# Turning the rounded intermediate rows of a decoder layer's feed-forward: one transposing transfer per tile, in place of TensorE transposes and ScalarE copies

## The chip, the cores and the metric

One core of one Trainium2 chip. The metric is the device time of one execution in microseconds. A core has engines with instruction streams of their own: TensorE (PE, with its weight loads as PEld), VectorE (DVE), ScalarE (ACT), GpSimd (POOL) and SyncE (SP), which here issues nearly all DMA transfers (SPq in the rows).

## The reference, cut to what matters

A decoder layer over 16 x 112 = 1792 tokens of width 1024: self-attention, cross-attention, and a feed-forward with simulated integer rounding. Only the last is touched:

```python
def fake_quant(t, axis):
    s = jnp.maximum(jnp.max(jnp.abs(t), axis=axis, keepdims=True) / 127.0, 1e-08)
    return jnp.clip(jnp.round(t / s), -128.0, 127.0) * s

def qlinear(x, w):                       # x: tokens x in, w: out x in
    return jnp.einsum('bsh,oh->bso', fake_quant(x, -1), fake_quant(w, 1))

gate, up = qlinear(x, w_gate), qlinear(x, w_up)     # 1024 -> 2752
h = jax.nn.silu(gate) * up
return qlinear(h, w_down)                           # 2752 -> 1024
```

The second rounding needs the largest value of each row of `h`, so all 2752 columns of a token must be there before one of them can be rounded.

## The kernel before

The program runs in five blocks one after the other: projections, self-attention, its output projection, cross-attention fused with its output projection, and the feed-forward (`ffn_block`, from line 2071). The integer weights (held as bf16) and their scales are made ready in the earlier blocks and lie in memory.

The feed-forward goes over 14 tiles of 128 tokens (`TILES`), unrolled. A tile's place in the double buffers is `At(half, i)`, `at.t` its number; a `Signal` holds one semaphore per buffer. The intermediate width 2752 is cut into 6 chunks (`CHUNKS`), five of 512 columns and one of 192, and, for the second product, into 22 blocks of 128 (`ROWS`; the last one padded with zeros, 2816 columns in all).

What each engine does for a tile:

- PE, `inner` (lines 2176 to 2185, the product itself in line 2058): for each chunk 8 matmuls for gate and 8 for up into `f_gate_acc` and `f_up_acc`. The first two chunks of tile 0 are done in the block before (`AHEAD`).
- DVE: multiplies each chunk by its scales (`f_gated`, `f_upped`, lines 2286 and 2287), takes the largest value of each row of `h` (line 2261), and then, once per tile, shifts the whole row by the scale's inverse and a rounding constant (line 2301) and writes the integers as bf16 into `whole` (line 2305). Last it adds the tile before to the residual (`finish`, lines 2269 and 2272).
- ACT applies silu to a chunk (line 2228); POOL multiplies gate and up into `h` (line 2251).
- PE, `turn` (line 2196): `whole` has tokens on the partitions, and the second product needs the 2752 columns there. So each of the 22 blocks of 128 x 128 is transposed on PE against an identity into PSUM (`f_turned`), in three pieces of 8, 8 and 6 blocks, and ACT copies each piece to `hT` in SBUF (`take`, line 2237).
- PE, `down` (line 2208): 2 x 22 matmuls of `hT` with the down weights into `f_acc`.
- SP: stores tile at-1 when it is finished (line 2155), loads `xq` for tile at+2 (line 2130) and `x` for tile at+1 (line 2133).

The order on PE is written out by hand. For tile `at` it is: inner chunk 0, the last piece (6 blocks) of the turning of tile at-1, inner chunks 1 to 5, `down(at-1)`, then the first two pieces (16 blocks) of the turning of tile `at`. So the transposes of a tile stand between the products of two others:

```python
def body(at, first, last):
    inner(at, range(AHEAD if at.t < 2 else 0, CHUNKS), None if first else at - 1)
    if first:
        inner(at + 1, range(AHEAD))
    else:
        down(at - 1)
    turn(at, range(PIECES if last else PIECES - 1))
```

After the last tile only `down(13)` is left on PE, and DVE finishes it in two halves (`finish_halves`, lines 2315 and 2317), each stored by a transfer of its own. There is one `whole` and one `hT`.

Of the kernel before, what the change touches and what calls it, by code (L numbers as in the profile page):

```python
# [12 lines left out]
BF16 = mybir.dt.bfloat16  # L13
U8 = mybir.dt.uint8
ALU = mybir.AluOpType
ACT = mybir.ActivationFunctionType
# [3 lines left out]
P = 128  # L20
# [11 lines left out]
ROWS = -(-INTER // P)  # L32
INNER = ROWS * P
TOK = B * S
TILES = TOK // P
KC = D // P
# [799 lines left out]
def part_of(at, n, j):  # L836

    return At(at.half * n + (at.i * n + j) // 2, (at.i * n + j) % 2)
# [1143 lines left out]
CHUNKS = -(-ROWS // CHUNK_ROWS)  # L1982
EARLY = 1
AHEAD = 2
# [86 lines left out]
def ffn_block(nc, sem, xqT, x, weights, down_rows, out, consts):  # L2071


    with ExitStack() as ctx:
# [2 lines left out]
        psum("f_ahead", [P, 2 * 2, HALF])  # L2077
        x_scale = weights.x_scale
        gate_scale, up_scale = (mem(f"f_{name}_scale", [P, INTER - AHEAD * HALF], F32) for name in ("gate", "up"))
        ident = mem("f_ident16", [P, P], BF16)  # L2080
        downT = mem("f_down", [P, KC, ROWS, P], BF16)
        down_scale = mem("f_down_scale", [P, D], F32)
        xq = [weights.xq, mem("f_xq1", [P, KC, P], BF16)]
# [7 lines left out]
        most = [mem(f"f_most{i}", [P, CHUNKS + 3], F32) for i in range(2)]  # L2091
        gate_acc, up_acc = weights.gate_acc, weights.up_acc
        acc = psum("f_acc", [P, 2, HALF])
        turned = [psum(f"f_turned{i}", [P, KC, P], BF16) for i in range(2)]
        pieces = [list(range(b, min(b + KC, ROWS))) for b in range(0, ROWS, KC)]
        PIECES = len(pieces)

        widths, chunk = CHUNK_WIDTHS, chunk_of
        pad_done = sem("f_pad_done")

        fixed_in = sem("f_fixed_in")
        inner_in = weights.inner_in
        scale_in = weights.scale_in + [sem(f"f_scale_in{c}") for c in range(AHEAD, CHUNKS)]
        down_in = sem("f_down_in")
# [10 lines left out]
        inverse_done = Signal(sem, "f_h_inverse")  # L2115
        shifted = Signal(sem, "f_shifted")
        whole_done = Signal(sem, "f_whole_done")
        turn_done = Signal(sem, "f_turn")
        turn_taken = Signal(sem, "f_turn_taken")
        down_done = Signal(sem, "f_down", per=2)  # L2120
        half_scaled, half_added = sem("f_half_scaled"), sem("f_half_added")
        y_done = Signal(sem, "f_y_done")
# [5 lines left out]
        def _(sp):  # L2128
# [7 lines left out]
                for dst, row in ((gate_scale, 0), (up_scale, ROWS)):  # L2136
                    weights.load_scale(sp, dst, (c - AHEAD) * HALF, row, c, scale_in[c])
            load_xq(At(0, 1))
            sp.dma_start(ident[:, :], consts["ident16"]).then_inc(fixed_in, 16)
            src = weights.scale_rows[2 * ROWS:2 * ROWS + KC, :].rearrange("r n -> (r n)").rearrange("(o n) -> o n", o=1)  # L2140
            sp.dma_start(down_scale[:, :], src.to_broadcast([P, D])).then_inc(down_scale_in, 16)
            for n in range(2):
# [5 lines left out]
                sp.wait_ge(weights.sum_stored[i], 16 * (TILES // 2))  # L2148
            sp.wait_ge(weights.xq_stored, 16 * TILES)

            def body(at, first, last):
                if not first:

                    sp.wait_ge(out_done[at - 1], out_done.count(at - 1))
                    sp.dma_start(out[ds((at - 1).t * P, P), :], xin[(at - 1).i][:, :]).then_inc(stored[at - 1], 16)
                if not (isinstance(at.half, int) and at.half == TILES // 2 - 1):

                    sp.wait_ge(up_done[part_of(at, CHUNKS, CHUNKS - 1)], up_done.count(part_of(at, CHUNKS, CHUNKS - 1)))
                    sp.wait_ge(silu_done[part_of(at, CHUNKS, CHUNKS - 1)], silu_done.count(part_of(at, CHUNKS, CHUNKS - 1)))
                    load_xq(at + 2)  # L2160
                if not first and not last:
                    sp.wait_ge(stored[at - 1], stored.count(at - 1))
                    load_x(at + 1)
# [8 lines left out]

        @block.tensor
        def _(pe):
            def inner(at, chunks, behind=None):
                pe.wait_ge(xq_in[at], xq_in.count(at))
                for c in chunks:
                    u = part_of(at, CHUNKS, c)
                    if at.t == 0:
                        pe.wait_ge(inner_in[c], 16)  # L2180

                    pe.wait_ge(up_done[u - 2], up_done.count(u - 2))
                    weights.multiply(pe, xq[at.i], u, c)
                    if behind is not None and c == chunks[0]:
                        turn(behind, [PIECES - 1])

            def turn(at, numbers):
                pe.wait_ge(whole_done[at], whole_done.count(at))
                if at.t == 0 and numbers[0] == 0:
                    pe.wait_ge(fixed_in, 16)  # L2190
                    pe.wait_ge(pad_done, 1)
                for n in numbers:
                    piece, u = pieces[n], part_of(at, PIECES, n)
                    pe.wait_ge(turn_taken[u - 2], turn_taken.count(u - 2))
                    for k in piece:
                        ins = pe.transpose(turned[u.i][:, k % KC, :], whole[:, k * P:(k + 1) * P], ident[:, :])  # L2196
                    ins.then_inc(turn_done[u], 1)

            def down(at):
                for n in range(PIECES - 2, PIECES):  # L2200
                    pe.wait_ge(turn_taken[part_of(at, PIECES, n)], turn_taken.count(part_of(at, PIECES, n)))
                if isinstance(at.half, int) and at.t == 0:
                    pe.wait_ge(down_in, 32)

                pe.wait_ge(y_done[at - 1], y_done.count(at - 1))
                for n in range(2):
                    for k in range(ROWS):
                        ins = pe.matmul(acc[:, n, :], hT[:, k, :], downT[:, 4 * n:4 * n + 4, k, :], start=k == 0, stop=k == ROWS - 1)  # L2208
                    ins.then_inc(down_done[at], 1)

            def body(at, first, last):
                inner(at, range(AHEAD if at.t < 2 else 0, CHUNKS), None if first else at - 1)
                if first:
                    inner(at + 1, range(AHEAD))
                else:
                    down(at - 1)
                turn(at, range(PIECES if last else PIECES - 1))
            straight(pe, TILES, body)
            down(At(TILES // 2 - 1, 1))

        @block.scalar
        def _(act):
            def body(at, first, last):
                act.wait_ge(xq_in[at], xq_in.count(at))
                for c in range(CHUNKS):
                    u = part_of(at, CHUNKS, c)
                    act.wait_ge(gate_done[u], gate_done.count(u))
                    act.activation(gated[u.i][:, 0:widths[c]], gated[u.i][:, 0:widths[c]], ACT.Silu, scale=x_scale[:, at.t:at.t + 1]).then_inc(silu_done[u], 1)  # L2228
                    if not first and c == (AHEAD if at.t == 1 else 0):
                        take(at - 1, PIECES - 1)  # L2230
                for n in range(PIECES if last else PIECES - 1):
                    take(at, n)

            def take(at, n):
                piece, u = pieces[n], part_of(at, PIECES, n)
                act.wait_ge(turn_done[u], turn_done.count(u))
                act.activation(hT[:, piece[0]:piece[-1] + 1, :], turned[u.i][:, 0:len(piece), :], ACT.Copy).then_inc(turn_taken[u], 1)  # L2237

            straight(act, TILES, body)

# [14 lines left out]
        def _(dve):  # L2255
# [18 lines left out]
            def body(at, first, last):  # L2274
# [26 lines left out]
                dve.tensor_scalar(h[:, :], h[:, :], m[:, CHUNKS + 2:CHUNKS + 3], ROUND, ALU.mult, ALU.add).then_inc(shifted[at], 1)  # L2301
                dve.wait_ge(shifted[at], shifted.count(at))

                dve.wait_ge(turn_done[part_of(at - 1, PIECES, PIECES - 1)], turn_done.count(part_of(at - 1, PIECES, PIECES - 1)))
                dve.tensor_scalar(whole[:, 0:INTER], h[:, :], ROUND, QMAX, ALU.subtract, ALU.min).then_inc(whole_done[at], 1)
                if not first:
                    finish(at - 1)
# [123 lines left out]
```

## Time and profile before

| | us |
|---|---|
| median of 3 runs | 2343.64 (2342.97 to 2344.5) |
| profiled execution, its own time | 2345.64 |
| its span, first to last instruction | 2343.9 |
| mean granted TensorE clock | 0.988 of full speed |

| engine | busy us | share of the span |
|---|---|---|
| PE | 2277.3 | 97% |
| PEld | 1774.7 | 76% |
| DVE | 1489.7 | 64% |
| ACT | 1167.6 | 50% |
| POOL | 875.1 | 37% |

The profile is of one execution. Times in its rows are microseconds from the start of the span, durations in ns where they say so. PE's matmuls are pipelined, so the durations of neighbouring ones overlap; the distance from start to start is what one takes of the engine. A bracket at the end of a timeline row is how long the engine was idle before it, and who ended the idle time. The feed-forward block begins near 1927 us.

### The profile page before, as it was taken

What the parts mean: (1) busy time and instruction counts of PE and PEld (TensorE: products, weight loads), DVE (VectorE), ACT (ScalarE), POOL (GpSimd) and SP (SyncE); (2) the same over time, 40 slices, a digit from 0 to 9 for tenths busy, and PEclk for the clock granted to TensorE, in tenths of its full rate; (3) what the DMA queues carried; (4) which work ended last, traced back from release to release, by engine and by line L of the source; (5) the groups of instructions that cost most, each with busy time, mean ns of one, the idle gap of its engine ahead of it and who ended that gap; (6) DMA issues with size and microseconds to landing.
All of it is one profiled execution on the core that took longest, in us unless ns stands there. A gap on an engine that the chain in (4) does not pass through costs nothing. (4 is left out here: it accounts for less than half of the span.)

```text
span 2343.9 us, 44184 instructions
## 1 busy us (share of the span) xinstructions
PE 2277.3 (97%) x16157; PEld 1774.7 (76%) x16157; DVE 1489.7 (64%) x3769; ACT 1167.6 (50%) x3136; POOL 875.1 (37%) x890
## 2 busy tenths in 40 slices
PE   7999999999999999989999989999999989999998
PEld 6888888877888888869999967888788865555554
DVE  6987885326555665654333269888988856555554
ACT  3544544335556555552111169888888842222221
POOL 3566774213333333310000047656665622222221
PEclk9999999999999999999999979999999999999999
DMA  6767666574444444363333654545544474111110
GB/s 249 237 243 243 251 225 240 202 247 138 145 148 150 156 156 156 112 237 117 120 114 90 160 157 112 138 119 126 160 124 116 109 255 167 46 45 46 46 45 37
DMA packets 184951, 350.70 MB, mean 150 GB/s; under 512 B 74077, under 2 KB 121745, under 8 KB 181553
## 3 DMA queue, kind: packets, MB, share of 16 engines
q1 hardware_dynamic: 179392, 329.77, 44.4%
q10 hardware_dynamic: 5345, 18.12, 2.1%
q8 instruction: 130, 2.13, 0.4%
q14 instruction: 84, 0.69, 0.1%
HBM read 234.97 MB, written 112.86 MB: 148 GB/s over the span
## 5 line engine op out<-in xcount | busy, mean ns | idle before, releaser
L1699 ACT ACTIVATE x_prob<-x_prob,x_least 112x375 f32<-112x375 f32 x512 | 309.1, 607 | 45.2 <-DVE x_least L1781 43.8
L1761 POOL TENSOR_TENSOR x_prob<-x_prob,x_inverse 112x375 f32<-112x375 f32 x128 | 110.6, 864 | 538.7 <-DVE x_inverse L1786 538.7
L1781 DVE CUSTOM_DVE_ANT_0 x_prob<-x_score,x_hide 112x375 f32<-112x375 f32 x512 | 272.7, 543 | 41.8 <-issue 39.0
L1907 PEld LDWEIGHTS x_turned_p<-x_ident,x_prob 112*125 112x125 f32 x1536 | 245.1, 192 | 53.8 <-issue 12.6
L138 PE MATMUL a_acc<-a_w_high,a_x_high 128*128 128x512 f32 x672 | 267.6, 398 | 6.4 <-DVE a_w_rest L214 6.4
L962 ACT ACTIVATE s_prob<-s_biased,s_least 112x112 f32<-112x112 f32 x512 | 193.2, 379 | 154.2 <-DVE s_least L1069 151.8
L1907 PE MATMUL x_turned_p<-x_ident,x_prob 112*125 112x112 f32 x1536 | 253.5, 274 | 14.7 <-ACT x_probT L1693 8.4
L140 PE MATMUL a_acc<-a_w_high,a_x_rest 128*128 128x512 f32 x672 | 263.2, 392 | 0.0
L139 PE MATMUL a_acc<-a_w_rest,a_x_high 128*128 128x512 f32 x672 | 262.7, 391 | 0.0
L1027 POOL TENSOR_TENSOR s_scaled<-s_prob,s_inverse 112x448 f32<-112x448 f32 x128 | 136.4, 1066 | 307.4 <-PE s_turned_p L1152 254.7
L1763 POOL TENSOR_SCALAR x_prob<-x_prob,x_inverse 112x375 f32<-112x375 f32 x384 | 223.0, 597 | 0.0
L2251 POOL TENSOR_TENSOR f_h<-f_gated,f_upped 128x512 f32<-128x512 f32 x84 | 96.6, 1154 | 331.8 <-ACT f_gated L2228 331.8
L1889 PE MATMUL x_score<-x_k,x_q 96*112 96x376 f32 x512 | 214.0, 422 | 5.9 <-PEq L2335 3.8
L138 PEld LDWEIGHTS a_acc<-a_w_high,a_x_high 128*128 128x128 f32 x672 | 126.8, 189 | 31.5 <-issue 6.8
L2228 ACT ACTIVATE f_gated<-f_gated,f_x_scale 128x512 f32<-128x512 f32 x84 | 56.7, 678 | 187.1 <-DVE f_gated L2286 187.1
L140 PEld LDWEIGHTS a_acc<-a_w_high,a_x_rest 128*128 128x128 f32 x672 | 126.7, 189 | 27.1
L1064 DVE TENSOR_TENSOR s_biased<-s_score,s_bias 112x448 f32<-112x448 f32 x128 | 79.6, 622 | 104.4 <-PE s_score L1144 103.2
L139 PEld LDWEIGHTS a_acc<-a_w_rest,a_x_high 128*128 128x128 f32 x672 | 127.0, 189 | 24.9
L1688 DVE COPY x_probT<-x_turned_p 125x336 f32<-125x336 f32 x256 | 129.1, 504 | 21.5 <-PE x_turned_p L1907 20.2
L2208 PE MATMUL f_acc<-f_down,f_hT 128*128 128x512 bf16 x616 | 135.2, 379 | 1.2 <-ACT f_hT L2237 1.2
L728 POOL TENSOR_TENSOR a_x_rest<-a_xin,a_x_high 128x1024 fp32r<-128x1024 f32 x28 | 75.0, 2678 | 152.7 <-ACT a_x_high L686 152.7
L138 PE MATMUL s_kv_acc<-kv_w_high,s_ctx_parts 128*125 128x256 f32 x384 | 128.9, 336 | 0.0
(180 smaller groups left out, 5807.3 us busy)
## 6 DMA issues: line engine op xcount, KB each, us to landing
s_ctx<-in_ctxT SPq DMA_DIRECT2D x16, 1504.0 KB, 6.6
i_raw<-in_w_inner SPq DMA_DIRECT2D x22, 1024.0 KB, 8.0
x_q<-cross_q SPq DMA_DIRECT2D x96, 224.0 KB, 5.0
x_k<-cross_kT SPq DMA_DIRECT2D x96, 188.0 KB, 3.3
a_xin<-x_T SPq DMA_DIRECT2D x28, 512.0 KB, 4.2
cross_kT<-s_k2T SPq DMA_DIRECT2D x16, 752.0 KB
ffn_gate_up<-i_result ACTq DMA_DIRECT2D x22, 512.0 KB, 5.2
i_raw<-in_w_down SPq DMA_DIRECT2D x8, 1408.0 KB, 8.1
```

The costliest lines, as they stand in the source:

```text
L138: pe.matmul(out, a[0], b[0], start=first, stop=False)
L139: pe.matmul(out, a[0], b[1], start=False, stop=False)
L140: return pe.matmul(out, a[1], b[0], start=False, stop=last)
L962: act.activation(prob[u.i][:, j, :], biased[u.i][:, j, :], ACT.Exp, bias=least[u.i][:, j:j + 1], scale=-1.0, accum_out=total[u.i][:, j:j + ...
L1027: pool.tensor_tensor(scaled[u.i][:, :, :], prob[u.i][:, :, :], inverse[u.i][:, :].rearrange("p (q o) -> p q o", o=1).to_broadcast([S, QUAD ...
L1688: copy(probT[Q % 2][:, :, h % QUADS, h // QUADS % 2, :], turned_p[bank][0:SC, 0:CH, 0:S]).then_inc(mine, 1)
L1699: act.activation(tile, tile, ACT.Exp, bias=least[u % RING][:, j:j + 1], scale=-1.0, accum_out=total[u % RING][:, j:j + 1]).then_inc(exp_do ...
L1763: pool.tensor_scalar(tile[:, j, :], tile[:, j, :], factor[:, j:j + 1], 1.0, ALU.mult, ALU.mult).then_inc(scale_done, 1)
L1781: dve.tensor_tensor_reduce(out=prob[u % RING][:, j, :], in0=score[h % SCORES][0:S, 0:S2], in1=hide[:, :], scale=-SCALE, scalar=-NEG, op0=A ...
L1889: pe.matmul(score[h % SCORES][0:S, 0:S2P], q_in[n % 2][:, j, h % HALF_HEADS // QUADS, :], k_in[n % 2][:, j, :], start=True, stop=True).the ...
L1907: ins = pe.transpose(turned_p[bank][0:SC, c, 0:S], prob[u % RING][:, j, c * SC:(c + 1) * SC], ident[0:S, 0:S])
L2208: ins = pe.matmul(acc[:, n, :], hT[:, k, :], downT[:, 4 * n:4 * n + 4, k, :], start=k == 0, stop=k == ROWS - 1)
```

## The change

`turn` moves from PE to SP: one `dma_start_transpose` per tile reads `whole` (128 x 2816, bf16) and writes all of `hT` (128 x 22 x 128). The transposes, the PSUM tiles `f_turned`, the identity with its load and the copies on ACT are gone. SP waits for `whole` of the tile, and for `down` of the tile before, which reads the same `hT`; only the last tile turns into a buffer of its own (`hT_last`, the space of `f_gate_scale`) and doesn't wait for that. `down` and the next writing of `whole` wait for the transfer (`h_turned`). On PE tile 1 now does all six chunks together, in its own turn. The diff:

```diff
--- before.py
+++ after.py
@@ -2077,7 +2077,6 @@
         psum("f_ahead", [P, 2 * 2, HALF])
         x_scale = weights.x_scale
         gate_scale, up_scale = (mem(f"f_{name}_scale", [P, INTER - AHEAD * HALF], F32) for name in ("gate", "up"))
-        ident = mem("f_ident16", [P, P], BF16)
         downT = mem("f_down", [P, KC, ROWS, P], BF16)
         down_scale = mem("f_down_scale", [P, D], F32)
         xq = [weights.xq, mem("f_xq1", [P, KC, P], BF16)]
@@ -2091,14 +2090,16 @@
         most = [mem(f"f_most{i}", [P, CHUNKS + 3], F32) for i in range(2)]
         gate_acc, up_acc = weights.gate_acc, weights.up_acc
         acc = psum("f_acc", [P, 2, HALF])
-        turned = [psum(f"f_turned{i}", [P, KC, P], BF16) for i in range(2)]
-        pieces = [list(range(b, min(b + KC, ROWS))) for b in range(0, ROWS, KC)]
-        PIECES = len(pieces)
+        LAST = At(TILES // 2 - 1, 1)
+        hT_last = gate_scale[:, :].bitcast(BF16)[:, 0:INNER].rearrange("p (k n) -> p k n", n=P)
+
+        def turned_h(at):
+
+            return hT_last if at.t == LAST.t else hT[:, :, :]
 
         widths, chunk = CHUNK_WIDTHS, chunk_of
         pad_done = sem("f_pad_done")
 
-        fixed_in = sem("f_fixed_in")
         inner_in = weights.inner_in
         scale_in = weights.scale_in + [sem(f"f_scale_in{c}") for c in range(AHEAD, CHUNKS)]
         down_in = sem("f_down_in")
@@ -2115,8 +2116,7 @@
         inverse_done = Signal(sem, "f_h_inverse")
         shifted = Signal(sem, "f_shifted")
         whole_done = Signal(sem, "f_whole_done")
-        turn_done = Signal(sem, "f_turn")
-        turn_taken = Signal(sem, "f_turn_taken")
+        h_turned = Signal(sem, "f_h_turned", dma=True)
         down_done = Signal(sem, "f_down", per=2)
         half_scaled, half_added = sem("f_half_scaled"), sem("f_half_added")
         y_done = Signal(sem, "f_y_done")
@@ -2136,7 +2136,6 @@
                 for dst, row in ((gate_scale, 0), (up_scale, ROWS)):
                     weights.load_scale(sp, dst, (c - AHEAD) * HALF, row, c, scale_in[c])
             load_xq(At(0, 1))
-            sp.dma_start(ident[:, :], consts["ident16"]).then_inc(fixed_in, 16)
             src = weights.scale_rows[2 * ROWS:2 * ROWS + KC, :].rearrange("r n -> (r n)").rearrange("(o n) -> o n", o=1)
             sp.dma_start(down_scale[:, :], src.to_broadcast([P, D])).then_inc(down_scale_in, 16)
             for n in range(2):
@@ -2148,7 +2147,17 @@
                 sp.wait_ge(weights.sum_stored[i], 16 * (TILES // 2))
             sp.wait_ge(weights.xq_stored, 16 * TILES)
 
+            def turn(at):
+                sp.wait_ge(whole_done[at], whole_done.count(at))
+                if at.t == 0:
+                    sp.wait_ge(pad_done, 1)
+                elif at.t < LAST.t:
+
+                    sp.wait_ge(down_done[at - 1], down_done.count(at - 1))
+                sp.dma_start_transpose(turned_h(at), whole[:, :]).then_inc(h_turned[at], 16)
+
             def body(at, first, last):
+                turn(at)
                 if not first:
 
                     sp.wait_ge(out_done[at - 1], out_done.count(at - 1))
@@ -2172,7 +2181,7 @@
 
         @block.tensor
         def _(pe):
-            def inner(at, chunks, behind=None):
+            def inner(at, chunks):
                 pe.wait_ge(xq_in[at], xq_in.count(at))
                 for c in chunks:
                     u = part_of(at, CHUNKS, c)
@@ -2181,40 +2190,22 @@
 
                     pe.wait_ge(up_done[u - 2], up_done.count(u - 2))
                     weights.multiply(pe, xq[at.i], u, c)
-                    if behind is not None and c == chunks[0]:
-                        turn(behind, [PIECES - 1])
-
-            def turn(at, numbers):
-                pe.wait_ge(whole_done[at], whole_done.count(at))
-                if at.t == 0 and numbers[0] == 0:
-                    pe.wait_ge(fixed_in, 16)
-                    pe.wait_ge(pad_done, 1)
-                for n in numbers:
-                    piece, u = pieces[n], part_of(at, PIECES, n)
-                    pe.wait_ge(turn_taken[u - 2], turn_taken.count(u - 2))
-                    for k in piece:
-                        ins = pe.transpose(turned[u.i][:, k % KC, :], whole[:, k * P:(k + 1) * P], ident[:, :])
-                    ins.then_inc(turn_done[u], 1)
 
             def down(at):
-                for n in range(PIECES - 2, PIECES):
-                    pe.wait_ge(turn_taken[part_of(at, PIECES, n)], turn_taken.count(part_of(at, PIECES, n)))
-                if isinstance(at.half, int) and at.t == 0:
+                pe.wait_ge(h_turned[at], h_turned.count(at))
+                if at.t == 0:
                     pe.wait_ge(down_in, 32)
 
                 pe.wait_ge(y_done[at - 1], y_done.count(at - 1))
                 for n in range(2):
                     for k in range(ROWS):
-                        ins = pe.matmul(acc[:, n, :], hT[:, k, :], downT[:, 4 * n:4 * n + 4, k, :], start=k == 0, stop=k == ROWS - 1)
+                        ins = pe.matmul(acc[:, n, :], turned_h(at)[:, k, :], downT[:, 4 * n:4 * n + 4, k, :], start=k == 0, stop=k == ROWS - 1)
                     ins.then_inc(down_done[at], 1)
 
             def body(at, first, last):
-                inner(at, range(AHEAD if at.t < 2 else 0, CHUNKS), None if first else at - 1)
-                if first:
-                    inner(at + 1, range(AHEAD))
-                else:
+                inner(at, range(AHEAD if first else 0, CHUNKS))
+                if not first:
                     down(at - 1)
-                turn(at, range(PIECES if last else PIECES - 1))
             straight(pe, TILES, body)
             down(At(TILES // 2 - 1, 1))
 
@@ -2226,15 +2217,6 @@
                     u = part_of(at, CHUNKS, c)
                     act.wait_ge(gate_done[u], gate_done.count(u))
                     act.activation(gated[u.i][:, 0:widths[c]], gated[u.i][:, 0:widths[c]], ACT.Silu, scale=x_scale[:, at.t:at.t + 1]).then_inc(silu_done[u], 1)
-                    if not first and c == (AHEAD if at.t == 1 else 0):
-                        take(at - 1, PIECES - 1)
-                for n in range(PIECES if last else PIECES - 1):
-                    take(at, n)
-
-            def take(at, n):
-                piece, u = pieces[n], part_of(at, PIECES, n)
-                act.wait_ge(turn_done[u], turn_done.count(u))
-                act.activation(hT[:, piece[0]:piece[-1] + 1, :], turned[u.i][:, 0:len(piece), :], ACT.Copy).then_inc(turn_taken[u], 1)
 
             straight(act, TILES, body)
 
@@ -2301,7 +2283,7 @@
                 dve.tensor_scalar(h[:, :], h[:, :], m[:, CHUNKS + 2:CHUNKS + 3], ROUND, ALU.mult, ALU.add).then_inc(shifted[at], 1)
                 dve.wait_ge(shifted[at], shifted.count(at))
 
-                dve.wait_ge(turn_done[part_of(at - 1, PIECES, PIECES - 1)], turn_done.count(part_of(at - 1, PIECES, PIECES - 1)))
+                dve.wait_ge(h_turned[at - 1], h_turned.count(at - 1))
                 dve.tensor_scalar(whole[:, 0:INTER], h[:, :], ROUND, QMAX, ALU.subtract, ALU.min).then_inc(whole_done[at], 1)
                 if not first:
                     finish(at - 1)
```

## Rows read from the trace of the kernel before

**Rows 1.** The page's busy shares of the engines: busy us (share of span) xinstructions.
```profile
PE 2277.3 (97%) x16157; PEld 1774.7 (76%) x16157; DVE 1489.7 (64%) x3769; ACT 1167.6 (50%) x3136; POOL 875.1 (37%) x890
```

**Rows 2.** The page's chain of work that ended last, by line.
```profile
PE f_acc L2208 6%; PE f_gate_acc L2058 5%; PE f_up_acc L2058 5%; PE f_turned L2196 1%; ACT f_hT L2237 0%; DVE f_upped L2287 0%; DVE f_y L2315 0%; DVE f_x L2317 0%; DVE f_gated L2286 0%; DVE f_whole L2256 0%; DVEq L2283 0%; DVEq L2281 0%
```

**Rows 3.** Timeline of tile 12: start us, us, engine line op.
```profile
2286.15 9.66 PE L2208 MATMUL f_acc<-f_down,f_hT 128*128 128x512 bf16 x44
...
2291.18 1.59 DVE L2305 TENSOR_SCALAR f_whole<-f_h 128x2752 bf16<-128x2752 f32 x1
...
2295.65 1.06 PE L2196 MATMUL f_turned<-f_ident,f_whole 128*128 128x128 bf16 x16
2295.85 1.28 DVE L2269 SCALAR_TENSOR_TENSOR f_y<-f_acc,f_most,f_down_scale 128x1024 f32<-128x1024 f32 x1 [3.07 <-PE f_acc L2208]
...
2296.54 1.89 PE L2058 MATMUL f_gate_acc<-f_gate_up,f_xq 128*128 128x512 bf16 x8
...
2299.99 0.50 PE L2196 MATMUL f_turned<-f_ident,f_whole 128*128 128x128 bf16 x6
...
2300.33 1.89 PE L2058 MATMUL f_gate_acc<-f_gate_up_late,f_xq 128*128 128x512 bf16 x8
...
2315.46 9.66 PE L2208 MATMUL f_acc<-f_down,f_hT 128*128 128x512 bf16 x44
```

**Rows 4.** Groups of instructions by line, 1915 to 2344 us.
```profile
L2237 ACT ACTIVATE f_hT<-f_turned 128x1024 bf16<-128x1024 bf16 (+1 forms) x42 | 38.1, 944 | 117.7 <-PE f_turned L2196 117.7
```

**Rows 5.** Timeline of the last tile, 2320 to 2330 us.
```profile
2320.49 1.59 DVE L2305 TENSOR_SCALAR f_whole<-f_h 128x2752 bf16<-128x2752 f32 x1
...
2328.34 9.66 PE L2208 MATMUL f_acc<-f_down,f_hT 128*128 128x512 bf16 x44 [1.15 <-ACT f_hT L2237]
```

**Rows 6.** Timeline of PE and DVE at the head of the stage.
```profile
1929.37 3.57 PE L2058 MATMUL f_gate_acc<-f_gate_up_late,f_xq 128*128 128x512 bf16 x8 [4.72 <-DVE f_upped L2287]
...
1935.31 1.89 PE L2058 MATMUL f_gate_acc<-f_gate_up_late,f_xq 128*128 128x512 bf16 x8
...
1948.57 1.59 DVE L2305 TENSOR_SCALAR f_whole<-f_h 128x2752 bf16<-128x2752 f32 x1
...
1963.72 2.54 PE L2208 MATMUL f_acc<-f_down,f_hT 128*128 128x512 bf16 x11
```

**Rows 7.** Stretches: us, busy by engine, granted clock, DMA share, GB/s.
```profile
1929.00:1931.00 2.00, 1.63 (x4) 0.59 (x5) 1.48 (x3) 1.99 (x3) 0.25 (x1) 0.50 0.90 256
...
1935.00:1937.00 2.00, 2.00 (x11) 0.87 (x9) 1.49 (x3) 0.72 (x1) 0.00 (x0) 1.00 0.96 306
...
1990.00:2000.00 10.00, 10.00 (x58) 5.29 (x57) 7.60 (x13) 1.18 (x2) 3.09 (x3) 1.00 0.01 2
...
2328.00:2330.00 2.00, 1.66 (x8) 0.81 (x9) 0.00 (x0) 0.25 (x1) 0.00 (x0) 1.00 0.63 262
```

**Rows 8.** DMA issues, whole span: count, KB each, median us to landing.
```profile
out<-f_x SPq DMA_DIRECT2D x13, 512.0 KB, 2.9
...
out<-f_x SPq DMA_DIRECT2D x2, 256.0 KB, 2.0
...
cross_q<-c_qT_parts SPq DMA_DIRECT2D x8, 896.0 KB, 7.4
...
cross_q<-c_x_parts SPq DMA_DIRECT2D x7, 32.0 KB, 1.9
```

**Rows 9.** q1 in 1335 to 1358 us (packets, MB, share); SP's issues there.
```profile
q1 hardware_dynamic: 11088, 3.67, 64.2%
...
1335.04 6.30 SPq L1303 DMA_DIRECT2D cross_q<-c_qT_parts  x3
1341.38 17.62 SPq L1286 DMA_DIRECT2D cross_q<-c_x_parts  x21
```

**Rows 10.** SP's issues at the head; then the landings of f_down.
```profile
1934.54 0.98 SPq L2144 DMA_DIRECT2D f_down<-ffn_down  x2
...
DMA to landing us min/median/max: 12.4/15.6/18.8
```

## The prediction

> **What bounds the kernel now.** I read the busy shares first: PE is busy 97% of the span, every other engine at most 64% [rows 1]. The chain that ended last spends 6% of the span on f_acc and 5% on each of f_gate_acc and f_up_acc: the feed-forward's products, with f_turned 1% and f_hT under 1% beside them [rows 2]. So the feed-forward stage, from about 1927 us to the end, is bound by PE, and I need its timeline tile by tile.
>
> In a steady tile [rows 3] the first of the 44 down products starts at 2286.15 and the same product of the next tile at 2315.46: a period of 29.31 us. Between them PE has no gap. Start to start: down 2286.15 to 2295.65, 9.50 us; 16 transposes until 2296.54, 0.89 us; chunk 0 until 2299.99, 3.45 us; 6 transposes until 2300.33, 0.34 us; chunks 1 to 5 until 2315.46, 15.13 us. These add up to 29.31. The rows' own durations overlap (9.66 us listed for what takes 9.50), so I price by starts: a transpose costs (0.89 + 0.34) / 22 = 56 ns.
>
> **What the change removes.** 22 transposes a tile, 1.23 us of PE each time, in a stage with no PE gap that could have absorbed them. For tiles 0 to 12 they stand between products: 13 x 1.23 = 16.0 us off the path. I take this tile's price for all of them, since the loop is unrolled from one body. The three copies per tile on ACT (42 in all, mean 944 ns [rows 4]) were hidden behind chunk products and their removal gives nothing, except behind the last tile, which I take below. The small load of the identity goes too: one SP issue of some 0.4 us, hidden.
>
> **What it adds.** One transfer per tile: 128 x 2816 bf16, 704 KB read and written in SBUF. Call T its time from the end of the wait on SP until PE can see the data. No transposing transfer is in this trace, so T is bounded by neighbours [rows 8, 9]. From below: a plain store of 256 KB lands in 2.0 us and one of 512 KB in 2.9 us, so 704 KB at that slope takes 2.9 + 0.9 x 192/256 = 3.6 us. From above: 21 small stores one behind the other took SP 17.62 us, 0.84 us each, and one of 32 KB needs 1.9 us to land; if each of the 22 blocks of 32 KB is paid like a transfer of its own, T = 22 x 0.84 + 1.9 = 20.4 us. Between these stands a transfer cut in small pieces. If a block is moved in rows of 256 B there are 22 x 128 = 2816 pieces. In the stretch 1335 to 1358 the 11088 packets of q1 carry 3.67 MB, 331 B each, and take 64.2% of 16 engines for 23 us, 21.3 ns each [rows 9]: 2816 x 21.3 / 16 = 3.7 us, and with the 1.9 us of the smallest one 5.6 us. The stores of 896 KB in that region, 2048 rows of 448 B each (112 floats), land in 7.4 us; scaled by pieces, 10.2 us. I take T = 8 us, between 5.6 and 10.2, since those rows are nearest in shape; 3.6 and 20.4 stay as the ends.
>
> The Trainium skill has two prices for this. VectorE: DVE Perf Modes, section The three transpose paths, gives 1309 ns for a DMA transpose of one 128 x 128 block against 390 ns on TensorE; as an estimate, 22 of them end to end are 28.8 us. DMA: Bandwidth & Descriptors, section Latency and other measured facts, gives 261 GB/s for transposing transfers; as an estimate, 704 KB would take 2.8 us. By the second the time would come out near the fast rival below, by the first beyond the slow one. No run here shows either; for TensorE the trace has 56 ns a block in a row where that page has 390 ns in isolation, so its single-block price need not hold for a row of blocks.
>
> **Where the transfer lies in the steady loop.** SP issues it once whole(at) is written and down(at-1) has read hT. From the start of down(at-1), whole(at) is done at 2291.18 + 1.59 - 2286.15 = 6.6 us and down's end is seen by DVE at 2295.85 - 2286.15 = 9.7 us [rows 3]. The later of the two decides: issue at 9.7, landing at 9.8 + T with 0.1 us for the semaphore. PE wants it after the next inner products, 28.08 us (29.31 - 1.23) after the start. So anything up to T = 18.3 us is hidden; T = 8 lands 10 us early. The new wait of DVE (whole(at+1) may overwrite whole once the transfer has read it) is reached at 28.08 + 5.0 us: hidden too. Behind the transfer on SP stand the store of out, the load of xq for tile at+2 and that of x. Three stores of many small rows occupied SP for 6.30 us, 2.1 each [rows 9], so SP is free by about 11.8; the store waits for DVE in any case, which begins to finish the tile at 9.7 with an instruction of 1.28 us and adds the residual after it, so it hardly moves; xq and x are needed over 20 us later. The DMA engines are nearly idle there: share 0.01 in 1990 to 2000 [rows 7]. If that cover were gone, each us of T over 18.3 would cost 12 us, once for each of the intervals between the 13 steady downs.
>
> **The first tile.** whole(0) is ready at 1950.2, and PE would want the turned rows at 1963.72 - 1.23 = 1962.5 [rows 6]. The transfer gets 12.3 us, but the down weights were issued at 1934.54 and land up to 18.8 us after issue, near 1954 [rows 10], with the two x loads queued behind them, so it may start only near 1955. From there T less its issue of 2.1 us ends at 1961, with T = 10 at 1963. I count 0 and keep 1.5 us for the range.
>
> **The last tile.** Here nothing hides T. Before: down(12) starts at 2315.46, down(13) at 2328.34, 12.88 us later, with 9.50 of it products and the rest transposes and copies [rows 3, 5]. After: whole(13) is done at 2320.49 + 1.59, 6.62 us after down(12) starts; its transfer goes to a buffer of its own and waits for nothing else; down(13) starts at max(9.50, 6.72 + T) = 14.72 us with T = 8. That is 1.84 us later than before. PE then idles 5.2 us. After the idle 4.72 us at the head of the stage the granted clock was 0.50 in 1929 to 1931 (the 1.2 GHz level) and 1.00 (2.4 GHz) from 1935 [rows 7]; the first 16 products took 1935.31 - 1929.37 = 5.94 us start to start [rows 6] instead of the 3.45 of a chunk, 2.5 us more. After the 1.15 us idle before today's last down the clock stayed at 1.00 (2328 to 2330 [rows 7]). I charge 2.5 us.
>
> **Sum.** -16.0 + 1.8 + 2.5 = -11.7 us. The profiled execution took 2345.64 us (span 2343.9 and 1.7 around it): 2333.9 us. The median of the unprofiled runs is 2.0 us lower, 2343.64, so I predict 2332 us, 0.5% faster.
>
> **Rivals.**
> 1. The transfer is as fast as a plain one, T = 3.6. The last down starts at 10.32, 2.56 earlier than before, with 0.8 us of idle and no clock loss: -16.0 - 2.6 = -18.6, 2325 us. For it: idle DMA engines and SBUF at both ends. Against: every row with small pieces is slower than a plain one.
> 2. T is 13.5 to 18.3 us: hidden in the loop, but first and last tile pay. At T = 15: first tile 1950.2 + 15.1 - 1963.72 = +1.6; twelve intervals -14.8; last tile +8.8 + 2.5: total -1.9, 2342 us, no change.
> 3. The other side: the transfer becomes the loop. Down(at) cannot start before down(at-1)'s end plus T, so the period is 9.8 + T once T is over 18.3. At T = 20.4: first tile 1970.7, +7.0; twelve intervals of 30.2 instead of 29.31, +10.7; last tile: whole(13) comes at about 4.5 us, 4.5 + 20.5 - 12.88 = +12.1, and 2.5 of clock: +32, 2376 us. It decides from T = 18.3, where the total is about +4.7. For it: one queue, 22 blocks, and small stores that cost 0.84 us apiece. Against: those were instructions of their own, and here SP issues one. The Trainium skill's 1309 ns a block (page named above) would make the period 38.6 us: over 2450 us.
> 4. That the removed transposes filled a wait anyway: against it speaks that none of the PE rows of the tile has an idle entry [rows 3]; I give it no share of its own.
>
> **How the numbers follow.** Two measurements of this kernel differ by up to 0.2% without meaning, about 4.7 us: faster is below 2339, slower above 2348. The forecast, T between 4 and 13.5 (2325 to 2338 us): 0.66. Rival 1: 0.08. Rival 2: 0.10. Rival 3: 0.16. So faster 0.74, same 0.10, slower 0.16. The range leaves out most of rival 3 and little else: 2324 (T near 3) to 2345 (T = 16 to 17 with a late first tile).
>
> **What would show it.** After: f_turned and f_hT copies gone from PE and ACT; a steady period of 28.1 us between first down products with no PE gap at down; a landing under 18 us for the new transfer, about 8; one PE gap of some 5 us before the last down, followed by slower matmuls and a granted clock of 0.5. Wrong if down in the steady loop waits for the transfer, if the period is over 28.3 without such a wait (transfer and PE disturbing each other in SBUF), or if SP's issue is so long that the stores of out come late.

## The result

The changed kernel takes 2328.64 us (median of 4 runs, 2328.41 to 2329.28) against 2344.07 us before (4 runs): ratio 0.9934, 95% interval [0.9921, 0.9946], 15.4 us faster. The forecast was 2332 us with a range of 2324 to 2345. Its direction and its mechanism hold; the gain is 3.7 us larger than forecast.

The busy shares, the DMA totals and the chain on the page of the changed kernel, then the DMA totals on the page of the kernel before:

```profile
PE 2260.3 (97%) x15849; PEld 1756.8 (76%) x15849; DVE 1486.1 (64%) x3769; ACT 1131.3 (49%) x3094; POOL 875.2 (38%) x890
...
DMA packets 224677, 360.73 MB, mean 155 GB/s; under 512 B 113805, under 2 KB 161473, under 8 KB 221281
...
PE f_acc L2202 5%; PE f_gate_acc L2058 5%; PE f_up_acc L2058 5%; DMA f_gate_scale<-f_whole 0%; DVE f_h L2283 0%; POOL f_h L2233 0%; DVE f_gated L2268 0%; DVE f_most L2243 0%; DVE f_whole L2287 0%; ACT f_gated L2219 0%; DVE f_upped L2269 0%; DVE f_y L2297 0%; DVE f_x L2299 0%; DVE f_most L2280 0%; DVE f_most L2276 0%
```

```profile
DMA packets 184951, 350.70 MB, mean 150 GB/s; under 512 B 74077, under 2 KB 121745, under 8 KB 181553
```

PE has 308 matmuls less (14 x 22) and 17.0 us less busy time; f_turned has left the chain, and in its place a transfer, `f_gate_scale<-f_whole`, that of the last tile, has entered it with under 1%. There are 39726 more packets, and the number under 512 B rose by the same amount (39728). The load of the identity, which is gone, was 144 packets (q1 has 219264 in e1_refill, which loads it again, and 219120 in the changed kernel). So 39728 + 144 = 39872 belong to 14 transfers, 2848 each. That fits a block being moved in its 128 rows of 256 B, 2816 packets a transfer, as the forecast had assumed, with 32 more that it hadn't.

The timeline of one steady period and of the end, PE, DVE and SP, which answers to [rows 3, 5]:

```profile
2269.39 9.66 PE L2202 MATMUL f_acc<-f_down,f_hT 128*128 128x512 bf16 x44
...
2274.42 1.59 DVE L2287 TENSOR_SCALAR f_whole<-f_h 128x2752 bf16<-128x2752 f32 x1
2278.88 1.89 PE L2058 MATMUL f_gate_acc<-f_gate_up,f_xq 128*128 128x512 bf16 x8
...
2279.12 3.67 SPq L2157 DMA_TRANSPOSE f_hT<-f_whole  x1
...
2282.85 0.57 SPq L2164 DMA_DIRECT2D out<-f_x  x1
...
2297.47 9.66 PE L2202 MATMUL f_acc<-f_down,f_hT 128*128 128x512 bf16 x44
...
2302.50 1.59 DVE L2287 TENSOR_SCALAR f_whole<-f_h 128x2752 bf16<-128x2752 f32 x1
2304.12 3.30 SPq L2157 DMA_TRANSPOSE f_gate_scale<-f_whole  x1
2307.17 1.28 DVE L2251 SCALAR_TENSOR_TENSOR f_y<-f_acc,f_most,f_down_scale 128x1024 f32<-128x1024 f32 x1 [3.07 <-PE f_acc L2202]
2309.38 11.36 PE L2202 MATMUL f_acc<-f_down,f_gate_scale 128*128 128x512 bf16 x44 [2.25 <-DMA f_gate_scale<-f_whole]
```

The period between first down products is 2297.47 - 2269.39 = 28.08 us, no PE row from down(0) to down(12) shows an idle time, and SP issues the transfer 9.73 us after the start of the down before it. At the end stands a gap of 2.25 us, ended by the transfer, and behind it a last down that takes 11.36 us instead of 9.66. The transfers themselves:

```profile
f_hT<-f_whole SPq DMA_TRANSPOSE x13, 5.2
f_gate_scale<-f_whole SPq DMA_TRANSPOSE x1, 5.2
```

T is 5.2 us, of which SP is held for 3.3 (2304.12, with nothing else in the queue) to 3.7. Where the 17.3 us between the two profiled spans lie, from the starts of PE's rows:

| stretch | before | after | difference |
|---|---|---|---|
| start of the span to the first product after the idle 4.72 us | 1929.37 | 1927.47 | -1.90 |
| from there to down(0) | 34.35 | 33.00 | -1.35 |
| down(0) to down(12), 12 periods | 351.74 | 337.00 | -14.74 |
| down(12) to down(13) | 12.88 | 11.91 | -0.97 |
| down(13) | 9.66 | 11.36 | +1.70 |
| its end to the end of the span | 5.90 | 5.86 | -0.04 |

The first row is code that the change doesn't touch, and it scatters by itself: in the profiled executions of the kernels below, whose code is the same up to there, the same product starts between 1926.53 and 1930.03. Without it the difference is 15.4 us, as between the medians; the second row scatters too (see the account of the head below), so that they agree this closely is in part luck. Below I therefore compare stretches from down(0) to the end of the span: 380.2 us before (2343.9 - 1963.72) and 366.1 after (2326.6 - 1960.47).

### The profile page after: what moved, and what is told of

It reads as the page before. It is cut to its first block and busy times, and to the rows that moved or that the text cites. A ratio compares the mean times of both kernels' runs of the same rounds, so it can differ in the third digit from the quotient of the medians.

```text
span 2326.6 us, 43522 instructions
## 1 busy us (share of the span) xinstructions
PE 2260.3 (97%) x15849; PEld 1756.8 (76%) x15849; DVE 1486.1 (64%) x3769; ACT 1131.3 (49%) x3094; POOL 875.2 (38%) x890
## 3 DMA queue, kind: packets, MB, share of 16 engines
q1 hardware_dynamic: 219120, 339.83, 47.1%
## 5 line engine op out<-in xcount | busy, mean ns | idle before, releaser
L138 PE MATMUL c_q_acc<-c_x_parts,c_w_high 128*128 128x256 f32 x448 | 127.7, 285 | 0.0
```

Of the source, the lines that this page charges most:

```text
L138: pe.matmul(out, a[0], b[0], start=first, stop=False)
```

## Experiments

**Transposes put back, nothing else (e1_refill).**

```diff
+            def refill(count):
+                for k in range(count):
+                    pe.transpose(spare[:, k % KC, :], ident[:, :], ident[:, :])
...
                     weights.multiply(pe, xq[at.i], u, c)
+                    if at.t > 0 and c == 0:
+                        refill(6)
...
                     down(at - 1)
...
+                if not last:
+                    refill(16)
```

> The changed kernel with 22 transposes of the identity a tile put back on TensorE, 16 behind each down product and 6 behind chunk 0, for tiles 0 to 12; nothing reads them, no copy on ScalarE, and the transposing transfer stays. Theory (the gain is TensorE's issue time, 56 ns a transpose): the steady period goes from 28.08 back to 29.31 us and the kernel from 2328.6 to 2328.6 + 13 x 1.23 = 2344.6 us; the transfer stays hidden. Rival (the gain came from what stood around the transposes, the hand-over with ScalarE's copies and PSUM buffers, or from the order on TensorE): the period stays below 28.6 and the kernel below 2336 us.

Measured: 2344.84 us, ratio to the kernel before 1.0002 [0.9993, 1.0011]. The timeline of its PE:

```profile
1960.39 9.66 PE L2212 MATMUL f_acc<-f_down,f_hT 128*128 128x512 bf16 x44
1989.70 9.66 PE L2212 MATMUL f_acc<-f_down,f_hT 128*128 128x512 bf16 x44
...
2312.13 9.66 PE L2212 MATMUL f_acc<-f_down,f_hT 128*128 128x512 bf16 x44
2324.04 11.26 PE L2212 MATMUL f_acc<-f_down,f_gate_scale 128*128 128x512 bf16 x44 [2.25 <-DMA f_gate_scale<-f_whole]
```

The period is 29.31 us again, to the digit. The copies on ACT, the PSUM buffers and the waits between PE and ACT are still gone in this kernel, and the time is back: the gain in the loop is PE's issue time for the transposes and nothing else. (Those of tile 13 were not put back; the end is as in the changed kernel, with the gap of 2.25 us and a slow last down.)

**No transfers but the first (e2_first_only).** `turn` returns at once for at.t > 0, and the waits for `h_turned` go with it.

> The changed kernel with the transfer of tile 0 alone; tiles 1 to 13 multiply the turned rows of tile 0 again (13 transfers left out, output differs). Theory (the transfers cost nothing in the loop, and at the end the gap of 2.25 us before the last down and 1.7 us of slower matmuls after it): period 28.08 as before, last down 9.5 us after the one before it and 9.66 us long, so 2.4 + 1.7 = 4.1 us less, 2324.5 us. Rival (a transfer of 704 KB from SBUF to SBUF slows the engines that work on SBUF beside it): also a period under 28.08 or shorter DVE rows, and a time under 2322 us.

Measured: 2327.27 us (2325.55 to 2328.38), ratio 0.9925 [0.9910, 0.9941]; 363.6 us from down(0) to the end, 2.55 less than the changed kernel and not the 4.1 expected. The period is 28.08 with no transfers in the loop behind tile 0's, and DVE's rows take as long as with them (f_y 1284 ns, f_whole 1594, f_h 1652 in the mean of both), so the rival is out: the transfers cost the loop nothing. The missing 1.5 us are in the last line:

```profile
2300.02 9.66 PE L2205 MATMUL f_acc<-f_down,f_hT 128*128 128x512 bf16 x44
2311.06 9.67 PE L2205 MATMUL f_acc<-f_down,f_hT 128*128 128x512 bf16 x44 [1.38 <-DVE f_y L2254]
```

The last down starts 11.04 us after the one before, not 9.5: there is one PSUM tile f_acc, and DVE must read tile 12 out of it first, from 9.7 to 11.0 us. The kernel before has this wait too, hidden there by a last down that starts only after 12.88 us; the forecast didn't see it.

**A busy PE before the last down (e3_busy).**

```diff
             straight(pe, TILES, body)
+            for _ in range(11):
+                pe.matmul(spare[:, :], hT[:, 0, :], downT[:, 0:4, 0, :], start=True, stop=True)
             down(At(TILES // 2 - 1, 1))
```

> The changed kernel with 11 matmuls (128x512, result unused, 11 x 216 ns = 2.4 us) in the gap between down of tile 12 and down of tile 13. Theory A (the 44 matmuls of the last down take 11.36 us in place of 9.66 because the granted clock fell in TensorE's idle 2.25 us): the clock stays at 1.00, the last down takes 9.66 us, the kernel 1.7 us less, 2326.9 us. Theory B (they are slow because the transfer of tile 13 and the store of tile 12 load SBUF at that time): the last down still takes over 11 us and the time stays at 2328.6 us.

Measured: 2327.25 us (2326.81 to 2328.44), ratio 0.9929 [0.9916, 0.9941]; 364.4 us from down(0) to the end, 1.71 less.

```profile
2298.48 9.66 PE L2203 MATMUL f_acc<-f_down,f_hT 128*128 128x512 bf16 x44
2307.98 2.54 PE L2212 MATMUL f_spare<-f_down,f_hT 128*128 128x512 bf16 x11
2310.40 9.67 PE L2203 MATMUL f_acc<-f_down,f_gate_scale 128*128 128x512 bf16 x44
```

The transfer and the store lie at the same place, the last down starts as late as before (11.92 us), it takes 9.67 us, and the granted clock is 1.00 from 2310 to 2320. So theory A: without PE's idle time it isn't slow. In the changed kernel these stretches (columns as in [rows 7]) show the clock still at 1.00 in the first us of the last down, and at its lower level (0.50, 1.2 GHz) from the second on:

```profile
2309.00:2310.00 1.00, 0.62 (x3) 0.31 (x4) 0.71 (x1) 0.00 (x0) 0.00 (x0) 1.00 0.08 16
2310.00:2311.00 1.00, 1.00 (x4) 0.40 (x3) 0.00 (x0) 0.00 (x0) 0.00 (x0) 0.59 0.46 172
2311.00:2312.00 1.00, 1.00 (x3) 0.30 (x2) 0.00 (x0) 0.00 (x0) 0.00 (x0) 0.50 0.81 336
2312.00:2313.00 1.00, 1.00 (x4) 0.41 (x3) 0.00 (x0) 0.00 (x0) 0.00 (x0) 0.50 0.04 16
2313.00:2314.00 1.00, 1.00 (x5) 0.39 (x4) 0.00 (x0) 0.00 (x0) 0.00 (x0) 0.71 0.00 0
2314.00:2315.00 1.00, 1.00 (x7) 0.42 (x5) 0.00 (x0) 0.00 (x0) 0.00 (x0) 1.00 0.00 0
```

**The last tile in halves (e4_halves).**

```diff
+                if at.t == LAST.t:
+                    sp.wait_ge(first_whole, 1)
+                    sp.dma_start_transpose(hT_last[:, 0:CUT, :], whole[:, 0:CUT * P]).then_inc(first_turned, 16)
+                    sp.wait_ge(whole_done[at], whole_done.count(at))
+                    sp.dma_start_transpose(hT_last[:, CUT:ROWS, :], whole[:, CUT * P:INNER]).then_inc(h_turned[at], 16)
+                    return
...
+                        if at.t == LAST.t and n == 0 and k == CUT:
+                            pe.wait_ge(h_turned[at], h_turned.count(at))
```

> The changed kernel with the last tile alone in two halves: DVE writes blocks 0 to 10 of whole first, their transfer starts while DVE writes the rest, and the down product waits for the second half only before block 11. Theory (a transfer's 5.2 us are 3.3 us of issue, in proportion to its blocks, and 1.9 us fixed): a half is issued in 1.65 us and lands in 3.5; the first lands 5.9 + 3.5 = 9.4 us after the start of the down before, the second at 11.1, before block 11 is wanted at 11.9; no gap, no clock loss, 2324.5 us. Rival (most of a transfer is fixed, so a half takes over 4.5 us): first half at over 10.4, second behind it at over 13, a gap remains, 2327 us or more.

Measured: 2326.78 us (2326.05 to 2327.46), ratio 0.9925 [0.9913, 0.9938]; 363.7 us from down(0) to the end, 2.45 less.

```profile
2297.62 9.66 PE L2214 MATMUL f_acc<-f_down,f_hT 128*128 128x512 bf16 x44
...
2303.57 1.38 SPq L2155 DMA_TRANSPOSE f_gate_scale<-f_whole  x1
2304.99 1.54 SPq L2157 DMA_TRANSPOSE f_gate_scale<-f_whole  x1
...
2308.75 9.66 PE L2214 MATMUL f_acc<-f_down,f_gate_scale 128*128 128x512 bf16 x44 [1.47 <-DVE f_y L2263]
```

Both halves are early enough; they land 3.6 and 3.9 us after their issue, between the 2.3 us of one block (below) and the 5.2 of 22. What ends the gap is f_y again, at 11.13 us. The gain of 2.45 is 0.78 of gap and 1.70 of clock, since the clock didn't fall behind this shorter gap (1.47 us).

**Three and four transfers in a row, tiles 1 to 12 (e5_three, e6_four).**

```diff
+                if 0 < at.t < LAST.t:
+                    for n in range(2):                      # 3 in e6_four
+                        sp.dma_start_transpose(turned_h(at), whole[:, :]).then_inc(again[at], 16)
+                        sp.wait_ge(again[at], ...)          # until this one has landed
                 sp.dma_start_transpose(turned_h(at), whole[:, :]).then_inc(h_turned[at], 16)
```

> The changed kernel with the transfer done three times over in tiles 1 to 12, each after the one before has landed, so T is about 3 x 5.3 = 16 us there; tiles 0 and 13 as they are. Theory (anything up to T = 18.3 us is hidden in the loop): no change, period 28.08, 2328.6 us. Rival (the transfer holds SP, its queue or SBUF, and late stores and loads of x and xq reach the path): over 2333 us.

> As the kernel with three transfers, with four: T about 4 x 5.3 = 21.2 us. Theory: the loop is now bound by down's end + T, period 9.8 + 21.2 = 31.0 us for 12 intervals, + 12 x 2.9 = 35 us, less some 2.5 us at the end (the last row of h is ready while TensorE waits): about 2361 us if the clock stays up, and up to 12 x 1.7 = 20 us more, 2381 us, if each idle time of 2.9 us costs what the 2.25 us before the last down cost. Rival (transfers of one queue overlap, or the loop has slack that the trace doesn't show): under 2340 us.

Measured: with three 2329.53 us (2329.24 to 2330.42) and 366.1 us from down(0) to the end, the same as with one. With four 2373.4 us (2371.84 to 2376.38), 1.3% slower than the kernel before (2345.01 us beside it). Six of PE's rows with four, one after the other:

```profile
2025.56 9.67 PE L2207 MATMUL f_acc<-f_down,f_hT 128*128 128x512 bf16 x44 [2.34 <-DMA f_hT<-f_whole]
2056.16 9.67 PE L2207 MATMUL f_acc<-f_down,f_hT 128*128 128x512 bf16 x44 [2.34 <-DMA f_hT<-f_whole]
2087.55 9.67 PE L2207 MATMUL f_acc<-f_down,f_hT 128*128 128x512 bf16 x44 [3.13 <-DMA f_hT<-f_whole]
2118.12 9.67 PE L2207 MATMUL f_acc<-f_down,f_hT 128*128 128x512 bf16 x44 [2.31 <-DMA f_hT<-f_whole]
2150.45 11.36 PE L2207 MATMUL f_acc<-f_down,f_hT 128*128 128x512 bf16 x44 [4.07 <-DMA f_hT<-f_whole]
2184.27 11.36 PE L2207 MATMUL f_acc<-f_down,f_hT 128*128 128x512 bf16 x44 [3.88 <-DMA f_hT<-f_whole]
```

Some 16 us are hidden and some 21 us are not: the edge at 18.3 us, worked out before the run, lies between. The shortest periods are 30.6 us, T = 20.8 by the forecast's formula (period = 9.8 + T); over the 12 intervals 382.1 us passed instead of 337.0, 45.1 more. Of this 6.8 us lie in the four intervals with a down of 11.36 us, and (382.1 - 6.8) / 12 - 9.8 = 21.5 us is the mean T, 5.4 us a transfer. The expectation of 2361 to 2381 us holds, though the clock fell in only four of the twelve, and so does rival 3's mechanism.

**The same bytes without transposing (e7_plain).** `sp.dma_start` in place of `sp.dma_start_transpose`, so the down product reads rows that aren't turned.

> The changed kernel with a plain transfer of the same 704 KB from whole to the same buffers, no transposing (output differs). It prices transposing by itself. Theory (what makes T 5.2 us is the issue of a transposing transfer on SP, 3.3 us): issue 0.35 us, landing 3.5 us or less, the gap before the last down gone, about 2326 us. Rival (704 KB from SBUF to SBUF simply take that long): landing about 5 us, 2328.6 us.

Measured: one run of 2326.78 us; SP's issue 0.47 us, landing 3.4:

```profile
f_hT<-f_whole SPq DMA_DIRECT2D x13, 704.0 KB, 3.4
f_gate_scale<-f_whole SPq DMA_DIRECT2D x1, 704.0 KB, 3.4
```

So the forecast's 3.6 us, from the slope of two stores, was near for a plain transfer, and transposing costs 1.8 us more. From down(0) to the end it takes 363.7 us, as with the halves: f_y holds the last down here too.

**One transfer per block (e8_blocks).** 22 transposing transfers of 128 x 128 per tile.

> The changed kernel with 22 transposing transfers of one block (128x128) a tile in place of one of 22 blocks, in all tiles. Theory (one instruction pays its fixed part once and 0.15 us a block): each of 22 instructions takes 0.5 us or more of SP, 22 x 0.5 + 2 = 13 us until the last lands; hidden in the loop, at the end the last down starts about 8 us later than now: 2337 us. Rival (a block costs the same in a transfer of its own, as 1309 ns each or as 0.15 us each): 28.8 us a tile and over 2450 us, or 5.2 us a tile and 2328.6 us.

Measured: one run of 2524.86 us. A row of SP at the end and two of PE, placed here by engine; then the landing time:

```profile
2476.64 28.33 SPq L2158 DMA_TRANSPOSE f_gate_scale<-f_whole  x22
...
2021.00 11.24 PE L2203 MATMUL f_acc<-f_down,f_hT 128*128 128x512 bf16 x44 [11.14 <-DMA f_hT<-f_whole]
2061.33 11.55 PE L2203 MATMUL f_acc<-f_down,f_hT 128*128 128x512 bf16 x44 [10.50 <-DMA f_hT<-f_whole]
```

```profile
f_hT<-f_whole SPq DMA_TRANSPOSE x286, 2.3
```

My expectation of 0.5 us an instruction was wrong by more than twice: an instruction of one block holds SP for 1.23 us in the median (28.33 / 22 = 1.29 with the gaps), 27 to 28 us a tile until the last is issued. The period is 40.3 us between these two downs and up to 42.6 elsewhere, PE idles over 10 us in each, and every down takes 11.0 us or more. This is the slow rival of the prediction with T near 30 us. The Trainium skill's 1309 ns for a DMA transpose of one block (VectorE: DVE Perf Modes, The three transpose paths) is near these 1.23 us. Here it is the price of an instruction with one block in it, and not that of a block: 22 blocks in one instruction landed after 5.2 us and not after 28.8. In one instruction, 22 blocks land in 5.2 us and one in 2.3: 2.9 / 21 = 0.14 us for each further block, 32 KB at 237 GB/s. The Trainium skill's 261 GB/s (DMA: Bandwidth & Descriptors, Latency and other measured facts) is near this slope, but not near the whole transfer, 704 KB in 5.2 us or 139 GB/s. The 2.8 us that the prediction estimated from it left out what a transfer pays beside its blocks, as an estimate 2.3 - 0.14 = 2.2 us here.

**Accumulators of its own for the last tile, alone and with the halves (e9_own_acc, e10_both), and the changed kernel beside them (e11_again).**

```diff
+        acc_last = psum("f_acc_last", [P, 2, HALF])
...
-                pe.wait_ge(y_done[at - 1], y_done.count(at - 1))
+                if at.t < LAST.t:
+                    pe.wait_ge(y_done[at - 1], y_done.count(at - 1))
+                into = acc_last if at.t == LAST.t else acc
```

> The changed kernel with PSUM accumulators of its own for the last tile's down product, so that it doesn't wait until DVE has read tile 12's (f_y). Theory (two things hold the last down, the transfer until 11.9 us after the down before it, and f_y until 11.1 us; here the transfer is the later one): nothing changes, last down at 11.9 us, 2328.6 us. Rival (f_y is what holds it): last down at 9.5 us, some 2326 us.

> The last tile in halves and with accumulators of its own. Theory (with the halves f_y alone held the last down, 1.47 us): it starts 9.5 us after the one before, or at 9.7 if the first half lands there, and takes 9.66; 1.5 us less than with the halves alone, 3.9 us less than the changed kernel: 2325.0 us. Rival (the first half, 11 blocks, lands only at 10.5 us or later, behind f_y in any case): the gap of about 1 us stays, 2326.5 us.

> The changed kernel itself, unchanged, timed beside the other two on the same chip: 2328.6 us, steady period 28.08, last down 11.9 us after the one before it. If the clock falls in the gap again the last down takes 11.36 us, if not 9.66.

Measured side by side, the kernel before at 2344.19 us: accumulators alone 2329.41 us, ratio 0.9937 [0.9922, 0.9953]; both 2325.02 us (2323.8 to 2325.86), ratio 0.9919 [0.9905, 0.9932]; the changed kernel 2329.3 us, ratio 0.9938 [0.9926, 0.9951]. First with the accumulators alone, then with both:

```profile
2298.50 9.66 PE L2205 MATMUL f_acc<-f_down,f_hT 128*128 128x512 bf16 x44
2310.41 11.36 PE L2205 MATMUL f_acc_last<-f_down,f_gate_scale 128*128 128x512 bf16 x44 [2.25 <-DMA f_gate_scale<-f_whole]
```

```profile
2296.84 9.66 PE L2217 MATMUL f_acc<-f_down,f_hT 128*128 128x512 bf16 x44
2306.47 9.67 PE L2217 MATMUL f_acc_last<-f_down,f_gate_scale 128*128 128x512 bf16 x44
```

Taking one of two waits away gives nothing as long as the other is later (11.91 us); with both gone the last down starts after 9.63 us, 2.28 us earlier, and keeps the full clock. Together that is 2.28 + 1.70 = 3.98 us, where 3.9 was expected. e10_both is the fastest kernel here, 4.3 us under the changed one beside it and 19.2 us under the kernel before. Its slowest run (2325.86) is under the fastest of the changed kernel (2328.32), though the intervals of the two ratios still overlap.

## Why the prediction was right, and where it was off

**What is removed: right.** 12 intervals lost 1.228 us each (29.31 to 28.08, 14.74 in all), forecast 1.23. The price was taken from starts and not from the listed durations, which made this exact, and e1_refill shows that it is the whole cause in the loop. The 13th share, that of tile 0, is in the head, where part was lost: PE now waits for f_upped before chunk 2 of tile 1.

```profile
1946.39 1.89 PE L2058 MATMUL f_up_acc<-f_gate_up_late,f_xq 128*128 128x512 bf16 x8
1948.78 1.90 PE L2058 MATMUL f_gate_acc<-f_gate_up_late,f_xq 128*128 128x512 bf16 x8 [0.50 <-DVE f_upped L2269]
```

From start to start this is 2.39 us instead of 1.73, so 0.66 are lost. In the kernel before 16 transposes stood in that place, while DVE read the first chunks of tile 1 out of PSUM. The forecast had named no such wait. The other -0.8 of the head is the clock's return after the idle 4.72 us, 5.14 instead of 5.94 us for the first 16 products. It varies between executions of the same code: from the first product to down(0) the changed kernel and the nine others whose code is the same there took 32.99 to 34.09 us. So the forecast's 16.0 us against 14.74 + 1.35 = 16.1 is right in the twelve intervals, and luck in the thirteenth share.

**T: the mechanism right, the term too large.** Forecast 8 us, measured 5.2; this makes 2.8 of the 3.7 us by which the forecast was short, all at the last tile (+1.84 forecast, -0.97 measured). The piece count was right to 1% (2816 forecast, 2848 counted), and the price of a piece to 4%: q1's share rose from 44.4 to 47.1% of 16 engines, 882 us or 22 ns for each of some 39800 packets, against the 21.3 ns of [rows 9]. That working gave 5.6 us. The mistake was to go halfway from there to 10.2, which had scaled the whole landing time of a store by pieces, its fixed part and the queue before it included.

**The steady loop: right.** Hidden up to 18.3 us: three transfers in a row cost nothing and four cost 45 us over 12 intervals. SP is held 3.3 to 3.7 us and not 2.1; the store of out follows at 2282.85, 13.5 us after the start of the down before (12.3 in the kernel before), and no PE row in the loop shows a wait. The row by which the forecast called the DMA engines idle, share 0.01 in 1990 to 2000, ends before the transfer's place begins (9.7 us after the down at 1993.03); in 2002 to 2008 the share was 0.30. It made no difference: T is 5.2 us in the loop and at the end alike.

**The first tile: right to count nothing.** The transfer of tile 0 landed 9.5 us after its issue in place of 5.2, behind the loads of the down weights, and down(0) did not wait. The 0.66 us lost in the head are a wait for f_upped in the new order on PE, not for the transfer.

**The last tile: the sign was off, one wait was missed.** The start of the last down was forecast as the later of 9.50 and 6.72 + T; there is a third term, f_y, at 11.0 us. It didn't decide in the changed kernel (6.72 + 5.2 = 11.9, and e9_own_acc gained nothing), but rival 1 was priced too low by it: with a plain transfer (T = 3.4) the last down starts at 11.1 us and not 10.3, as e7_plain shows. The clock loss was charged at 2.5 us and was 1.70, 0.8 more of the 3.7. The sum was -16.0 + 1.8 + 2.5 = -11.7; measured it is -16.1 - 1.0 + 1.7 = -15.4.

**The rivals.** Rival 3 is real and close by: the same transfer written as 22 instructions is 180 us slower than the kernel before (2345.01 us beside it). What kept it out here was that SP issues one instruction, which was the forecast's argument against it.

## What to carry to other kernels

In this stage, where PE had no gaps, moving transposes to the DMA engines was worth their start-to-start time on PE, as long as the transfer landed before its slack ended. Work that slack out first, for it is also the budget that decides between a gain and a loss. Use one transposing transfer for many blocks, and at the end of the stage, where nothing hides it, split the last one so that its first part lands while the engine still works. There list every wait of the last consumer: two were close together here, and removing either alone changed nothing or only part.

## What the runs showed of the hardware

- A transposing transfer from SBUF to SBUF landed after 2.3 us with one block of 128 x 128 bf16 and 5.2 us with 22; a plain one of the same 704 KB after 3.4 us. With 11 blocks it landed after 3.6 and 3.9 us. It holds SP while it is issued: 1.23 us for one block, 1.38 and 1.54 for 11, 3.3 for 22, against 0.47 for the plain one; so the hold is not in proportion to the blocks.
- TensorE's clock after an idle time isn't told by its length alone. Before the last down it fell behind 2.22 to 2.30 us in each of the five kernels with such a gap (the changed kernel, e1_refill, e5_three, e9_own_acc, e11_again), read from the longer last down and in the changed kernel from the granted clock, 0.50. It didn't fall behind eight idle times of 2.31 to 3.13 us between the tiles of e6_four, where it fell behind 3.76 us and more. What else sets it stays open; no run was made for it. A fall cost the 44 products of a down 1.70 us in all of these but e1_refill (1.60).
